# Two inverse-transform tiles issued ahead of the layer-norm wait in TensorE's program

## The chip, the cores and the metric

The kernel runs on one core of one Trainium2 chip. The metric is the device time of one execution in microseconds; the time before is the median of three runs. The engines are TensorE (PE; its weight loads are shown as PEld), VectorE (DVE), ScalarE (ACT), GpSimd (POOL) and SyncE (SP), each with a program of its own; they meet at semaphores only.

## What is computed

The input is a batch of 32 images with 48 channels of 56 x 56. A first layer is a window attention block with an MLP behind it. A second layer works on the 3136 tokens of each image: a layer norm, a mixer that goes through a Fourier transform over the tokens, another layer norm and a quantized feed-forward network. The part around the change is the mixer, cut here to what matters:

```
def _L1_attn_ref(x, w1, ..., w2, ...):               # x = _ln_t(t), tokens by 48 channels
    h = jnp.einsum('bnc,hc->bnh', x, w1)             # mixer_in, 96 channels
    h = jax.nn.relu(_bn(h, ...))
    X = jnp.fft.fft(h, axis=1, norm='ortho')         # dft1, then dft2 with twiddles
    xr = jax.nn.relu(X.real * rd - X.imag * idg + rb)
    xi = jax.nn.relu(X.imag * rd + X.real * idg + ib)
    y = jnp.fft.ifft(xr + 1j * xi, axis=1, norm='ortho').real
    o = jnp.einsum('bnh,ch->bnc', y, w2)             # done before the inverse transform
    return _bn(o, ...)                               # added to t
```

The kernel applies w2 (mixer_out) ahead of the inverse transform, which it splits in two steps: idft2 over one factor of the 3136 = 49 x 64 tokens and idft1, with twiddles, over the other.

## The kernel before, in words

Three parts follow each other: statistics of the input, window attention in 128 groups, and a part of rounds that takes the last two thirds of the time. The change lies in this last part. Images go through it two at a time, 16 pairs, with one image on partitions 0 to 63 and the other on 64 to 127. `rounds` calls `body(f, m, t)` on each engine with three different pairs: f in the front (MLP of the first layer, layer norm "A", mixer_in, dft1), m in the middle (dft2, gates, mixer_out, idft2, idft1) and t in the tail (layer norm "F", feed-forward, output). The calls are body(0, None, None), body(1, 0, None), fourteen with all three, body(None, 15, 14) and body(None, None, 15).

The order of work on each engine is written out by hand in its own `body`. TensorE's (line 1135) runs, per round: dft2 beside layer norm F; the MLP and feed-forward stretch, 9 steps of `mlp_up`, dft2, mixer_out, `ffn_down` and `mlp_down`; then the loop at line 1164, 9 steps of one idft2 tile (BESIDE_LN), one `centre` and, two steps behind, one `variance` of layer norm A; then the lines of the change; then dft1 (10 tiles) with one idft1 tile between each two (lines 1184 to 1188); then a wait for ScalarE's and VectorE's copies of dft1.

The pieces that the change touches or passes:

- `mixer_in(f, n)`, line 1041, 13 tiles of 5 columns, each of them 10 products (20 instructions, as each float32 product is two; the last tile has 4 columns). It reads `mixer_tokens` (`ln`), which VectorE writes in `layernorm` (line 1207) from ScalarE's two passes over the variance (lines 876 and 879). PE waits once for all of them, line 1173. ScalarE copies each tile through a Relu to `mixer_in` (`hm`, line 975), and PE waits once for all of these ahead of dft1, line 1180.
- `idft1(m, n)`, line 1096. It waits for VectorE's copies of idft2 (`z_s`, line 1280) when n is 0, and for its bank. Call n does the upper half of the partitions of tile n-1 and the lower half of tile n, so calls 0 and 1 hold the lower halves of tiles 0 and 1 and the upper half of tile 0: 30 products, 60 instructions. The calls n + 2 follow between dft1's tiles.
- VectorE's `residual(m, n)`, line 1288, adds idft1's tile n to `tokens_tail`. It stands in VectorE's order behind layer norm A; residual 0 also waits for GpSimd's copy of the tokens (`cp_s`, line 852).
- The PSUM banks are given out ahead of time by `bank_of`. Tiles 0 and 1 of idft1 are in banks 6 and 7, where dft2, mixer_out and idft2 tiles of the same pair lie before them; layer norm, mixer_in and dft1 use banks 0 to 5. `free` waits for the copy of the tile that was in a bank before.

All matmuls are recorded at line 1003, the helper `mm`.

Of the kernel before, what the change touches and what calls it, by code (L numbers as in the profile page):

```python
# [102 lines left out]
def build(nc, x, wpack, cpack, twiddles, out):  # L103
# [12 lines left out]
    with ctx:  # L116
# [26 lines left out]
        def c(name, p=slice(0, 128)):  # L143
            a, n = C_AT[name]
            return csb[p, a:a + n]
# [579 lines left out]
        with ExitStack() as part:  # L725
# [263 lines left out]
            def _(pe):  # L989
# [7 lines left out]
                def free(kind, idx):  # L997

                    s, rnd, ev = before(kind, idx)
                    pe.wait_ge(s.sem, s.done(rnd, ev))  # L1000

                def mm(dst, lhs, rhs, start=True, stop=True):
                    return nc.tensor.matmul(dst, lhs, rhs, start=start, stop=stop)  # L1003

                def mlp_up(f, k):

                    pe.wait_ge(xm_in[k % XR], 32 * (XR_N[k % XR] * f + k // XR + 1))
                    free("up", HB * k)
                    free("up", HB * k + 1)
                    for b in range(2):  # L1010
                        own = slice(64 * b, 64 * b + 64)
                        mm(bank_of["up", HB * k + b][:, 0:CH], w("w1", own)[:, 0:128], xmi[own, k % XR, :])\
                            .then_inc(up_ps.sem, 1)
                    free("up", HB * k + 2)
                    mm(bank_of["up", HB * k + 2][:, 0:CH], w("w1")[:, 128:256], xmi[:, k % XR, :])\
                        .then_inc(up_ps.sem, 1)
# [10 lines left out]
                def centre(ln, i, n, ready, tokens):  # L1027
                    if ready is None:
                        pe.wait_ge(c2_s.sem, c2_s.done(i))
                    else:  # L1030
                        pe.wait_ge(ready.sem, ready.done(i, n))
                    free("xc" + ln, n)
                    mm(bank_of["xc" + ln, n][:, 0:CH], c("cen"), tokens[:, n * CH:(n + 1) * CH])\
                        .then_inc(xc_ps[ln].sem, 1)

                def variance(ln, i, n):
                    pe.wait_ge(sq_s[ln].sem, sq_s[ln].done(i, n))
                    free("var" + ln, n)
                    mm(bank_of["var" + ln, n][:, 0:CH], c("avg"), sq[:, n % (LAG + 1), :]).then_inc(vr_ps[ln].sem, 1)
# [22 lines left out]
                def dft2(m, n):  # L1062

                    s, cnt = X_T[n]
                    free("x", n)
                    for r in range(cnt):
                        ins = mm(bank_of["x", n][0:MH, r * 2 * NJ:(r + 1) * 2 * NJ],
                                 fa[:, s + r, :], f2[:, (s + r) % K1, :])
                    ins.then_inc(x_ps.sem, 1)

                def mixer_out(m, n):

                    s, cnt = T_T[n]
                    free("t", n)
                    pe.wait_ge(g_s.sem, g_s.done(m, 2 * T_LAST[n] + 1))
                    for r in range(cnt):
                        tile, row = divmod(s + r, 4)
                        for ri in range(2):
                            ins = mm(bank_of["t", n][64 * ri:64 * ri + NJ, r * C:(r + 1) * C],
                                     g[:, tile % GR, row, ri, :], wa2[0:MH, :])  # L1080
                    ins.then_inc(t_ps.sem, 1)
# [14 lines left out]
                def idft1(m, n):  # L1096

                    if n == 0:
                        pe.wait_ge(z_s.sem, z_s.done(m))
                    if n < NY:  # L1100
                        free("y", n)
                    for r in range(Y_T[0][1]):
                        for b in range(2):
                            if 0 <= n - b < NY and r < Y_T[n - b][1]:
                                own = slice(64 * b, 64 * b + 64)
                                ins = mm(bank_of["y", n - b][64 * b:64 * b + C, r * NA:(r + 1) * NA],
                                         z[own, Y_T[n - b][0] + r, :], i2[own, Y_T[n - b][0] + r, :])
                                if b and r == Y_T[n - b][1] - 1:
                                    ins.then_inc(y_ps.sem, 1)

                def ffn_up(t, k):

                    for j in range(HB):
                        n = HB * k + j

                        s, _, ev = before("fup", n)
                        if s is ln_s["F"]:
                            pe.wait_ge(s.sem, s.done(t, max(ev, k)))
                        else:
                            pe.wait_ge(ln_s["F"].sem, ln_s["F"].done(t, k))  # L1120
                            free("fup", n)
                        pe.nop(nofuse=True)
                        mm(bank_of["fup", n][:, 0:CH], fw1q[:, 128 * j:128 * j + 128], xq[:, k, :])\
                            .then_inc(fu_ps.sem, 1)
# [10 lines left out]
                def body(f, m, t):  # L1135
                    live.update(front=f, mid=m, tail=t)
                    if m is not None:
                        dft2(m, 0)
                    for n in range(NCH + LAG):
                        if t is not None and n < NCH:  # L1140
                            centre("F", t, n, None, xb)
                        if m is not None and n + 1 < X1:
                            dft2(m, n + 1)
                        if t is not None and n >= LAG:
                            variance("F", t, n - LAG)
                        if m is not None:
                            for k in T_AFTER[n + 1] if n + 1 < X1 else ():
                                mixer_out(m, k)
                    if t is not None:
                        ffn_up(t, 0)  # L1150
                    for n in range(NCH + 2):
                        if t is not None and 0 < n < NCH:
                            ffn_up(t, n)
                        if f is not None and 0 < n <= NCH:
                            mlp_up(f, n - 1)
                        if m is not None and X1 + n < NX:
                            dft2(m, X1 + n)
                            for k in T_AFTER[X1 + n]:
                                mixer_out(m, k)
                        if t is not None and 0 < n <= NCH:  # L1160
                            ffn_down(t, n - 1)
                        if f is not None and n > 1:
                            mlp_down(f, n - 2)
                    for n in range(NCH + LAG):
                        if m is not None:
                            for kind, k in BESIDE_LN[n]:
                                (mixer_out if kind == "t" else idft2)(m, k)
                        if f is not None and n < NCH:
                            centre("A", f, n, x1_s, xa)
                        if f is not None and n >= LAG:  # L1170
                            variance("A", f, n - LAG)
                    if f is not None:
                        pe.wait_ge(ln_s["A"].sem, ln_s["A"].done(f))
                        for n in range(len(H_T)):
                            mixer_in(f, n)
                    if m is not None:
                        idft1(m, 0)
                        idft1(m, 1)
                    if f is not None:
                        pe.wait_ge(h_s.sem, h_s.done(f))  # L1180
                    if f is not None and m is not None:

                        pe.wait_ge(x_ps.sem, x_ps.done(m))
                    for n in range(len(A_T)):
                        if f is not None:
                            dft1(f, n)
                        if m is not None and n + 2 <= NY:
                            idft1(m, n + 2)
                    if f is not None:
                        pe.wait_ge(a_s.sem, a_s.done(f))  # L1190
                        pe.wait_ge(a2_s.sem, a2_s.done(f))
# [4 lines left out]
                pe.wait_ge(s_tw, 32)  # L1196
                pe.wait_ge(s_fold, 5)
                rounds(pe, body)

            @block.vector  # L1200
# [283 lines left out]
```

## Time and profile before

| | |
|---|---|
| median of 3 runs | 3092.44 us (3086.37 to 3093.13) |
| profiled execution, its own time | 3092.51 us |
| its span, first to last instruction | 3090.6 us |
| mean granted TensorE clock | 0.985 of full speed |
| busy: PE, ACT, DVE, POOL | 87%, 65%, 63%, 16% |

The span is what the profiler sees from the first to the last instruction; the device time has 1.9 us around it. "PEclk" is the granted clock as a share of the full 2.4 GHz. In rows in order of time, an entry joins like instructions that follow each other, gives start and length, their count behind the x, and in brackets the engine's idle time before them with what ended it.

### The profile page before, as it was taken

To read this page: it belongs to the slowest core of one execution; us is meant where nothing else is said; L and a number is where in the kernel's file an instruction comes from. 1 tells how busy PE (TensorE), PEld (TensorE's weight loads), DVE (VectorE), ACT (ScalarE), POOL (GpSimd) and SP (SyncE) were. 2 spreads that over 40 slices of the span, in tenths; PEclk is the share of its full clock that TensorE was granted. 3 is DMA by queue.
4 is the path that set the end of the run, shared out by engine and by line. 5 is a ranking of instruction groups with operands and counts; after the bars stand their busy time and mean duration, and the time that the engine had idled before them with its cause. 6 is when DMAs were issued, how large, how long until landed. Compare 5 with 4: busy or idle time off the path is not lost.

```text
span 3090.6 us, 133553 instructions
## 1 busy us (share of the span) xinstructions
PE 2695.6 (87%) x56874; PEld 1873.7 (61%) x56874; DVE 1940.6 (63%) x3440; ACT 2004.7 (65%) x4241; POOL 487.6 (16%) x624
## 2 busy tenths in 40 slices
PE   0199999999999688999899999999999999899986
PEld 0077777777777455664664755646646557466463
DVE  5578888888888633646546556465465564564656
ACT  0077777777777556657657667576586675764764
POOL 4022222222222200001011011010010110100102
PEclk9999999999999799999999999999999999999998
DMA  9722222222222100001001010010010100100001
GB/s 174 153 56 64 64 64 64 64 64 65 65 64 65 46 17 18 15 20 33 9 27 32 3 33 17 18 33 9 27 33 2 34 19 16 33 13 23 22 5 31
DMA packets 146423, 124.80 MB, mean 40 GB/s; under 512 B 106064, under 2 KB 139856, under 8 KB 144336
## 3 DMA queue, kind: packets, MB, share of 16 engines
q1 hardware_dynamic: 137648, 97.95, 13.9%
q0 software_dynamic: 8192, 19.28, 1.9%
q8 instruction: 233, 3.82, 0.5%
q10 hardware_dynamic: 288, 3.24, 0.3%
q14 instruction: 62, 0.51, 0.1%
HBM read 81.86 MB, written 38.54 MB: 39 GB/s over the span
## 4 chain that ended last, share of the span: by engine, by line
PE 40%; ACT 15%; DVE 6%; issue 4%; DVEq 0%; ACTq 0%; POOLq 0%; POOL 0%
PE bank L1003 40%; ACT var_rstd L876 3%; ACT gate_t L895 2%; ACT gate_u L899 2%; ACT gate_t L897 2%; ACT squares L868 2%; ACT gate_u L906 1%; ACT ffn_y L924 1%; DVE ffn_y L1267 1%; ACT mixer_out L916 1%; DVE gate_t L1228 1%; DVE gate_u L1231 1%; DVE ffn_hidden L1270 1%; DVE tokens_front L1259 1%; ACT mlp_hidden L862 1%
## 5 line engine op out<-in xcount | busy, mean ns | idle before, releaser
L843 POOL TENSOR_TENSOR out_chunk<-tokens_tail,ffn_o 128x448 f32<-128x448 f32 x112 | 117.9, 1052 | 1784.7 <-DVE ffn_o L1275 1784.7
L653 DVE TENSOR_REDUCE max<-bank 113x16 f32<-113x784 f32 x256 | 248.1, 969 | 66.1 <-PE bank L567 66.1
L1003 PE MATMUL bank<-xmid_chunk,weights 64*128 64x448 f32 (+1 forms) x672 | 232.0, 604 | 44.3 <-ACT ffn_o L929 17.3
L656 DVE TENSOR_TENSOR shifted<-bank,max 113x784 f32<-113x784 f32 x256 | 249.8, 976 | 32.8 <-DVE max L653 0.2
L489 ACT ACTIVATE probsT<-bank 113x392 f32<-113x392 f32 x512 | 228.3, 506 | 53.9 <-PE bank L583 53.9
L1003 PEld LDWEIGHTS bank<-forward_twiddles,dft 128*96 128x96 f32 x1600 | 196.3, 166 | 108.7 <-issue 57.9
L1226 DVE SCALAR_TENSOR_TENSOR gate_u<-bank,minus_rd,gate_t 96x256 f32<-96x256 f32 (+1 forms) x208 | 97.6, 469 | 251.7 <-ACT gate_u L899 246.0
L1003 PE MATMUL bank<-forward_twiddles,dft 128*96 128x128 f32 x1600 | 218.2, 280 | 24.0 <-DVE gate_t L1228 14.9
L567 PE MATMUL bank<-k,q 64*49 64x98 f32 x8192 | 202.6, 247 | 26.2 <-issue 25.5
L868 ACT ACTIVATE squares<-bank 128x448 f32<-128x448 f32 x224 | 121.4, 542 | 157.5 <-PE bank L1003 157.5
L567 PEld LDWEIGHTS bank<-k,q 64*49 64x49 f32 x8192 | 180.0, 121 | 67.6 <-issue 67.5
L1288 DVE SCALAR_TENSOR_TENSOR tokens_tail<-bank,bn_offset_col,tokens_tail 128x490 f32<-128x490 f32 (+1 forms) x112 | 76.4, 683 | 226.0 <-PE bank L1003 225.9
L449 POOL TENSOR_TENSOR x_mid_group<-proj_out,x_residual 128x392 f32<-128x392 f32 x128 | 129.6, 1012 | 555.2 <-DVE proj_out L677 553.3
L1003 PE MATMUL bank<-wa,mixer_tokens 128*49 128x96 f32 x4096 | 177.9, 251 | 43.5 <-DVE mixer_tokens L1207 43.5
L1003 PE MATMUL bank<-squares,constants 128*128 128x448 f32 x448 | 202.7, 546 | 12.3 <-ACT var_rstd L876 12.2
L981 ACT COPY dft<-bank 128x500 f32<-128x500 f32 x64 | 34.4, 537 | 272.5 <-PE bank L1003 270.6
L862 ACT ACTIVATE mlp_hidden<-bank 128x448 f32<-128x448 f32 x336 | 166.6, 549 | 68.2 <-PE bank L1003 67.9
L1003 PEld LDWEIGHTS bank<-wa,mixer_tokens 128*49 128x49 f32 x4096 | 174.7, 127 | 55.1 <-DVE mixer_tokens L1207 55.1
L1003 PE MATMUL bank<-mlp_hidden,weights 128*64 128x448 f32 (+1 forms) x672 | 204.3, 559 | 0.0
L1003 PE MATMUL bank<-constants,mixer_in 113*64 113x50 f32 x6144 | 201.2, 223 | 0.7 <-ACT mixer_in L975 0.7
L583 PE MATMUL bank<-constants,shifted 49*128 49x49 f32 x4096 | 179.8, 227 | 17.2 <-DVE shifted L656 2.1
L1003 PEld LDWEIGHTS bank<-constants,mixer_in 113*64 113x64 f32 x6144 | 187.8, 138 | 6.6 <-ACT mixer_in L975 0.9
(127 smaller groups left out, 5732.4 us busy)
## 6 DMA issues: line engine op xcount, KB each, us to landing
x_stats_in<-x_dram SPq DMA_DIRECT2D x32, 588.0 KB, 22.8
x_group<-x_dram SPq DMA_DIRECT2D x256, 73.5 KB, 2.5
x_residual<-x_dram SPq DMA_DIRECT2D x256, 73.5 KB, 1.9
x_mid<-x_mid_group POOLq DMA_DIRECT2D x256, 73.5 KB, 2.1
xmid_chunk<-x_mid SPq DMA_DIRECT2D x224, 84.0 KB, 2.1
out_dram<-out_chunk SPq DMA_DIRECT2D x224, 84.0 KB, 1.9
forward_twiddles<-twiddles_dram ACTq DMA_DIRECT2D x1, 1600.0 KB, 6.4
inverse_twiddles<-twiddles_dram ACTq DMA_DIRECT2D x1, 1568.0 KB, 10.3
```

What stands on the lines that cost most here:

```text
L449: nc.gpsimd.tensor_tensor(xm[:, o, :], xt[:, o, :], res[:, e, :], ALU.add)\
L489: nc.scalar.activation(pt[PROW, e, :, h2, b, :, :], T[h2][PROW, 0:2 * W4 * WT].rearrange("p (r w t) -> p r w t", r=2, w=W4), ACT.Exp, scal ...
L567: ins = nc.tensor.matmul(psum[64 * h2:64 * h2 + WT, 2 * b + r, n * 2 * WT:(n + 1) * 2 * WT], q[own, e, b, n, h2, :], k[own, e, b, n, :, :] ...
L583: ins = nc.tensor.transpose(T[h2][:, at:at + WT], p[rows, b, r, n, :, :].rearrange("p s t -> p (s t)"), c("ident", rows)[:, rows])
L653: nc.vector.tensor_reduce(top, src, AX.X, ALU.max).then_inc(mxs.sem, 1)
L656: nc.vector.tensor_tensor(p[PROW, b, :, :, :, 0:WT].rearrange("p r w s t -> p r (w s) t"), src, top.unsqueeze(3).to_broadcast([64 + WT, 2, ...
L843: nc.gpsimd.tensor_tensor(ob[:, k % 2, :], xb[:, tok], o16[:, k % 2, :], ALU.add)\
L862: nc.scalar.activation(hid[:, k % 2, j, :], bank_of["up", HB * k + j][:, 0:CH], ACT.Gelu)\
L868: nc.scalar.activation(sq[:, n % (LAG + 1), :], bank_of["xc" + ln, n][:, 0:CH], ACT.Square)\
L876: nc.scalar.activation(ve[:, n % 2, :], bank_of["var" + ln, n][:, 0:CH], ACT.Ln, bias=c("lneps"))\
L1003: return nc.tensor.matmul(dst, lhs, rhs, start=start, stop=stop)
L1226: nc.vector.scalar_tensor_tensor(tile(ur, 1), xi, nrd[own, :], tile(tr, 1), ALU.mult, ALU.add)\
```

## The change

In TensorE's program the two calls `idft1(m, 0)` and `idft1(m, 1)` stand ahead of the wait for layer norm A and `mixer_in`, where they stood behind them.

```diff
--- before
+++ after
@@ -1169,13 +1169,13 @@
                             centre("A", f, n, x1_s, xa)
                         if f is not None and n >= LAG:
                             variance("A", f, n - LAG)
+                    if m is not None:
+                        idft1(m, 0)
+                        idft1(m, 1)
                     if f is not None:
                         pe.wait_ge(ln_s["A"].sem, ln_s["A"].done(f))
                         for n in range(len(H_T)):
                             mixer_in(f, n)
-                    if m is not None:
-                        idft1(m, 0)
-                        idft1(m, 1)
                     if f is not None:
                         pe.wait_ge(h_s.sem, h_s.done(f))
                     if f is not None and m is not None:
```

## Rows read from the trace of the kernel before

**Rows 1.** The page: busy time of each engine; the chain's shares by engine.

```profile
PE 2695.6 (87%) x56874; PEld 1873.7 (61%) x56874; DVE 1940.6 (63%) x3440; ACT 2004.7 (65%) x4241; POOL 487.6 (16%) x624
...
PE 40%; ACT 15%; DVE 6%; issue 4%; DVEq 0%; ACTq 0%; POOLq 0%; POOL 0%
```

**Rows 2.** The chain that ended last, one round: start us, us, what.

```profile
1451.58 15.69 PE bank L1003 x406
...
1468.44 0.62 ACT var_rstd L876
...
1469.09 0.59 ACT var_rstd L879
...
1469.70 0.97 DVE mixer_tokens L1207
...
1470.71 30.51 PE bank L1003 x895
```

**Rows 3.** Order of time in the same round, all engines.

```profile
1466.23 1.77 PE L1003 MATMUL bank<-squares,constants 128*128 128x448 f32 x4
...
1467.49 0.68 DVE L1280 COPY idft<-bank 128x512 f32<-128x512 f32 x1
...
1468.57 2.09 DVE L1207 SCALAR_TENSOR_TENSOR mixer_tokens<-bank,constants,var_rstd 128x448 f32<-128x448 f32 x2 [0.39 <-ACT var_rstd L879]
...
1470.71 10.77 PE L1003 MATMUL bank<-wa,mixer_tokens 128*49 128x96 f32 x256 [2.71 <-DVE mixer_tokens L1207]
...
1480.87 1.15 ACT L975 ACTIVATE mixer_in<-bank 128x480 f32<-128x480 f32 x2 [0.23 <-PE bank L1003]
...
1481.41 2.00 PE L1003 MATMUL bank<-inverse_twiddles,idft 64*48 64x49 f32 x60
...
1483.34 1.37 PE L1003 MATMUL bank<-constants,mixer_in 113*64 113x50 f32 x40
1483.54 0.73 DVE L1288 SCALAR_TENSOR_TENSOR tokens_tail<-bank,bn_offset_col,tokens_tail 128x490 f32<-128x490 f32 x1 [12.88 <-PE bank L1003]
```

**Rows 4.** Order of time in the kernel's drain, the last idft2 copy and idft1.

```profile
3043.02 0.69 DVE L1280 COPY idft<-bank 128x512 f32<-128x512 f32 x1 [0.24 <-PE bank L1003]
...
3043.77 7.37 PE L1003 MATMUL bank<-inverse_twiddles,idft 64*48 64x49 f32 x256 [0.80 <-DVE idft L1280]
```

**Rows 5.** Order of time in the round without a pair in the middle.

```profile
1122.19 13.54 PE L1003 MATMUL bank<-wa,mixer_tokens 128*49 128x96 f32 x256 [2.87 <-DVE mixer_tokens L1207]
...
1136.39 11.31 PEld L1003 LDWEIGHTS bank<-constants,mixer_in 113*64 113x64 f32 x384 [0.86 <-ACT mixer_in L975]
1136.42 11.41 PE L1003 MATMUL bank<-constants,mixer_in 113*64 113x50 f32 x384 [0.69 <-ACT mixer_in L975]
```

**Rows 6.** GpSimd's last copy of that round, in order of time.

```profile
1446.30 0.56 POOL L852 COPY tokens_tail<-tokens_front 128x448 f32<-128x448 f32 x1
```

**Rows 7.** Stretches: us, busy of PE, PEld, DVE, ACT, POOL, then PEclk, DMA share, GB/s.

```profile
2575.70:2577.00 1.30, 1.30 (x16) 1.30 (x18) 0.00 (x0) 0.00 (x0) 0.00 (x0) 0.50 0.00 0
...
1481.41:1501.22 19.81, 19.81 (x642) 18.96 (x640) 8.77 (x13) 2.35 (x5) 0.00 (x0) 1.00 0.02 4
```

**Rows 8.** Stretches from one mixer_in start to the next, four of fourteen.

```profile
1225.17:1347.36 122.19, 112.85 (x1762) 73.83 (x1763) 68.02 (x140) 80.91 (x169) 11.68 (x14) 1.00 0.08 22
1347.36:1470.71 123.35, 114.52 (x1762) 74.97 (x1762) 68.12 (x140) 81.09 (x169) 11.77 (x14) 0.99 0.08 22
...
1592.89:1716.08 123.19, 114.55 (x1763) 74.79 (x1763) 68.03 (x140) 81.08 (x169) 11.68 (x14) 0.99 0.08 22
...
2575.70:2699.29 123.59, 114.28 (x1763) 75.16 (x1763) 68.04 (x140) 80.90 (x169) 11.68 (x14) 0.99 0.08 22
```

**Rows 9.** Order of time on PE in the MLP stretch of two rounds.

```profile
1532.37 1.02 PE L1003 MATMUL bank<-xmid_chunk,weights 64*128 64x448 f32 x4 [0.57 <-ACT mlp_hidden L862]
1534.62 1.02 PE L1003 MATMUL bank<-xmid_chunk,weights 128*128 128x448 f32 x2 [1.23 <-ACT ffn_o L929]
...
1656.81 1.68 PE L1003 MATMUL bank<-xmid_chunk,weights 128*128 128x448 f32 x2 [1.23 <-ACT ffn_o L929]
```

**Rows 10.** Order of time, mixer_in in one of the two longest rounds.

```profile
2575.70 12.17 PE L1003 MATMUL bank<-wa,mixer_tokens 128*49 128x96 f32 x256 [2.71 <-DVE mixer_tokens L1207]
```

## The prediction

> **What bounds the kernel now.** I read the page first, then the chain of work that ended last, then a stretch by stretch table with one stretch per round, and last the order of time around the moved tiles. The page has TensorE (PE) busy for 87% of the span, and PE holds 40% of the chain, ScalarE 15% and VectorE 6% [rows 1]. Which of them a change must relieve depends on the part of the round. Here the chain reads: 15.69 us of PE, then ScalarE's two passes over the last variance, then VectorE's last mixer_tokens, then 30.51 us of PE without a break [rows 2]. So ahead of mixer_in PE waits for a chain that runs through two other engines, and from mixer_in to the end of the round PE itself is the bound. Time taken from either stretch shortens the round.
>
> The gap is 2.71 us of idle PE, ended by VectorE at 1470.66 (1468.57 + 2.09), after which mixer_in starts at 1470.71 [rows 3]. It is 2.71 [rows 3, 10] in each of the 15 rounds that have both a pair f in the front and a pair m in the middle. Those are the rounds that the change touches: body(1, 0, None) and the fourteen after it. The body without m has no moved tiles, and the two without f have no mixer_in, so there the order stays.
>
> **What is moved.** idft1(m, 0) and idft1(m, 1): 60 PE instructions, issued from 1481.41 to 1483.34, 1.93 us, with their last product drained after 2.00 us [rows 3]. No DMA goes with them, no instruction is added or removed, and no queue but PE's changes order. They have two waits. One is for VectorE's last idft2 copy, which ends at 1468.17 (1467.49 + 0.68) and in VectorE's order stands ahead of the last two mixer_tokens [rows 3]. The other is for banks 6 and 7, which are freed by the same copies.
>
> **Step 1, the gap takes them.** After such a copy PE started 0.06 us later in the drain of the kernel (3043.02 + 0.69, start at 3043.77) [rows 4]. So I expect idft1 from 1468.23 to 1470.16, its last product out by 1470.23. mixer_in, due at 1470.71, still starts then: 0.48 us to spare. Cost in the gap: nothing; if that cover were gone each us of lateness would be a us of the round. Behind mixer_in 1.93 us of PE work disappears.
>
> **Step 2, what they hid there.** dft1 waits for ScalarE's last mixer_in Relu. That ends at 1482.02 (1480.87 + 1.15), while mixer_in's instructions end at 1481.41 [rows 3]. Today idft1 covers this; after the change PE must stand still. The one round without a pair in the middle shows this very sequence: mixer_in's products are out at 1135.73 (1122.19 + 13.54), so by the same 0.07 its issue ends at 1135.66, and dft1's first product starts at 1136.42 [rows 5]. New stall: 0.76 us. Bounds: 0.61, if PE started the instant ScalarE ends, and 0.86, the idle that the weight load shows there [rows 5]. I take 0.76, the same wait in the same kernel.
>
> Saving per round 1.93 - 0.76 = **1.17 us**, bounds 1.07 and 1.32. Over 15 rounds: 17.6 us (16.1 to 19.8).
>
> **Step 3, who else notices.** VectorE's residual(m, 0) can run at about 1470.7 in place of 1483.54; its other input, GpSimd's copy, was done at 1446.86 (1446.30 + 0.56) [rows 3, 6]. VectorE then only idles where residual(m, 0) was: the next dft copy waits for PE anyway. The dft1 and idft1 tiles behind are interleaved as before, PE without idle in all 19.81 us of that stretch [rows 7], so they only come earlier. What is late next is the same PE, then the next round's gates on ScalarE, all of which start from PE's dft2 and move with it. I price this at nothing, because all of them follow PE's end of the round.
>
> **Step 4, the clock.** The rounds are not alike [rows 8]. Of the fourteen from one mixer_in start to the next, six last 122.18 or 122.19 us, six 123.19 to 123.35, and two 123.58 and 123.59. The granted clock tells why: it is 1.00 in the short ones, and in the long ones PE is put to 0.50, the lower of its two levels (1.2 for 2.4 GHz), for one short dip. In the six it begins in the MLP stretch behind PE idles of 0.57 and 1.23 us: the same two instructions take 1.68 us in place of 1.02 [rows 9]. These six cost on average 1.09 us (their mean of 123.27 against 122.18). In the two it begins at the end of our gap: mixer_in takes 12.17 us there in place of 10.77, and the clock of its first 1.30 us reads 0.50 [rows 7, 10]. That is 1.40 each. The same gap and the same idles stand in rounds that keep 1.00, so whether a dip comes depends on where the round lies in time. After the change the gap holds 1.93 us of work, and the idle left is about 0.2 and 0.5 us before mixer_in and 0.7 behind it, less than the 1.23 us of the MLP stretch. I expect the two dips of 1.40 to go: 2.8 us. The other six I keep, since their stretch is unchanged.
>
> The Trainium skill (TensorE: Matmul & The Clock Gate, "Why this matters for your kernels") advises against idle gaps between bursts of matmuls, as they bring the clock down. That speaks for the change, and the trace agrees in two rounds of fifteen. The same page (Part 1) says that the monitor runs freely beside the program. By that rule a shorter round also moves the MLP stretch against the monitor, and its dips need not stay six; that is rival B.
>
> **The sum.** 17.6 + 2.8 = 20.4 us. The profiled execution took 3092.51 us, 1.9 more than its span of 3090.6, and the median of the three runs is 3092.44, so either base gives 3092.5 - 20.4 = **3072.1 us**, 0.66% less. A measurement of this kernel can tell about 0.2%, 6.2 us, from no change; the three runs themselves lie 6.8 us apart, more than the six dips cost together.
>
> **Rivals.**
> A. *idft1 comes late and pushes mixer_in.* Its place is the gap, its price the 1.93 us that would stand ahead of mixer_in plus the 0.76 us newly exposed behind it. If idft1 only got going once VectorE's last mixer_tokens were done, mixer_in would start 1.93 later, the old place would be 1.93 shorter, and the 0.76 would remain: 15 x 0.76 = 11.4 us slower, 3103.9. It decides from the point where idft1 starts later than 1469.95, 1.7 us after the copy it needs (then mixer_in is late by the 1.17 that is saved). Against it: the copy ends at 1468.17 in VectorE's fixed order, ahead of both remaining layer norm steps, and the drain shows a start 0.06 behind such a copy [rows 3, 4]. Halfway, with idft1 at 1469.4, mixer_in is 0.62 late, and 15 x 0.55 = 8.3 us are left beside the dips.
> B. *The dips are redistributed.* If the MLP stretch got a dip in all 15 rounds, nine more: 9 x 1.09 = 9.8 us back, 3081.9. If it got none, 6.5 us less, 3065.6. Both leave the sign. For it: the dips come and go with the phase of the round [rows 8], and the round gets 1.17 us shorter. A redistribution by more than four dips either way lies mostly within the range.
> C. *The gain is given back later.* If another engine or a transfer paced the round, the 17.6 would turn into waits behind dft1 and only the dips would be left, 3089.7, within 0.2%. Against it: the chain goes through the gap and through 30.51 us of unbroken PE [rows 2], VectorE idled 12.88 us before its residual and GpSimd was done 24 us before the gap's end [rows 3, 6].
>
> **Chances.** The forecast with its small variants: 0.64. B: 0.28. A in full: 0.03. C, or A in a form that leaves under 6.2 us: 0.05. Faster 0.92, same 0.05, slower 0.03. Range 3063 to 3080: the low end takes the saving at 1.32 a round (2.2 more) and no dip in the MLP stretch (6.5 more); the high end takes 1.07 (1.5 less) and six dips more (6.5). Wider ends would only serve A and C, together under 1 in 10.
>
> **What would show it.** In the changed profile: PE's idle before idft1's 60 instructions about 0.3 us and ended by VectorE's idft copy; idle before mixer_in's first instruction 0.4 to 0.5, still ended by mixer_tokens; mixer_in's start no more behind the last mixer_tokens than before; dft1 behind an idle of 0.7 ended by ScalarE's mixer_in; rounds of about 121.0 us at clock 1.00; no dip that starts at mixer_in. The prediction is wrong if mixer_in starts later against the variance products than now (step 1), if the idle before dft1 is well over 0.8 (step 2), if a new idle shows behind dft1 (step 3), or if long rounds are more or fewer than six (step 4).

## The result and the profile after

The changed kernel takes 3073.34 us in the median of five runs (3072.30 to 3082.93), against 3092.44 before (3086.37 to 3101.60): a ratio of 0.9947, 95% interval 0.9922 to 0.9973. Measured again beside other kernels it was 0.9925 (0.990 to 0.995). The forecast was 3072.1 us, in a range of 3063 to 3080. The profiled execution was one of the two long ones, 3082.14 us with a span of 3080.2; what makes it long lies ahead of all that was edited (last section).

Order of time in the changed kernel, around the gap of one round; the rows answer to [rows 3].

```profile
1473.56 1.77 PE L1003 MATMUL bank<-squares,constants 128*128 128x448 f32 x4
...
1474.82 0.69 DVE L1280 COPY idft<-bank 128x512 f32<-128x512 f32 x1
...
1475.56 2.00 PE L1003 MATMUL bank<-inverse_twiddles,idft 64*48 64x49 f32 x60 [0.23 <-DVE idft L1280]
...
1475.89 2.10 DVE L1207 SCALAR_TENSOR_TENSOR mixer_tokens<-bank,constants,var_rstd 128x448 f32<-128x448 f32 x2 [0.39 <-ACT var_rstd L879]
...
1477.90 0.73 DVE L1288 SCALAR_TENSOR_TENSOR tokens_tail<-bank,bn_offset_col,tokens_tail 128x490 f32<-128x490 f32 x1
...
1478.05 10.77 PE L1003 MATMUL bank<-wa,mixer_tokens 128*49 128x96 f32 x256 [0.49 <-DVE mixer_tokens L1207]
...
1488.20 1.15 ACT L975 ACTIVATE mixer_in<-bank 128x480 f32<-128x480 f32 x2 [0.23 <-PE bank L1003]
...
1489.50 1.37 PE L1003 MATMUL bank<-constants,mixer_in 113*64 113x50 f32 x40 [0.68 <-ACT mixer_in L975]
...
1490.91 0.68 DVE L1328 COPY dft<-bank 128x500 f32<-128x500 f32 x1 [12.28 <-PE bank L1003]
```

Count from the start of the last variance products, the first row. mixer_in starts 4.49 us later, and it was 4.48 before (1466.23 to 1470.71): the 60 instructions delay nothing. They start 0.05 us after the copy that they need (1474.82 + 0.69). The 12.88 us in which VectorE waited for its first residual are now 12.28 us in which it waits for dft1: its idle has moved from one side of the residual to the other, and costs nothing on either.

PE's waits in the whole span, changed kernel: who for whom, us in total, times, longest.

```profile
PE bank L1003 <- DVE mixer_tokens L1207: 12.1, 18, 2.9
...
PE bank L1003 <- ACT mixer_in L975: 10.9, 16, 0.7
...
PE bank L1003 <- DVE idft L1280: 4.2, 16, 0.8
```

The same three of the kernel before:

```profile
PE bank L1003 <- DVE mixer_tokens L1207: 45.3, 18, 2.9
...
PE bank L1003 <- DVE idft L1280: 0.8, 1, 0.8
...
PE bank L1003 <- ACT mixer_in L975: 0.7, 1, 0.7
```

This is the trade in three lines: 33.2 us of waiting for the layer norm go, 10.2 for the Relu and 3.4 for idft2's copy come, in 15 rounds. The difference, 19.6, is 2.2 more than the rounds win (15 x 1.16, next view). Each of the two new breaks in PE's work lets the last product's 0.07 us (1.93 us of issuing, 2.00 until it is out) count as work ahead of an idle, which is 2.1 us in 15 rounds, so idle alone overstates the gain.

Stretches from one mixer_in start to the next in the changed kernel, four of fourteen (columns as in [rows 7]):

```profile
1356.29:1478.05 121.76, 114.60 (x1762) 74.96 (x1763) 68.00 (x141) 81.08 (x169) 11.68 (x14) 0.99 0.08 22
1478.05:1599.07 121.02, 112.99 (x1762) 73.86 (x1763) 68.00 (x141) 80.88 (x169) 11.68 (x14) 1.00 0.08 22
1599.07:1721.09 122.02, 114.68 (x1762) 74.87 (x1763) 67.99 (x141) 81.10 (x169) 11.69 (x14) 0.99 0.08 22
1721.09:1842.11 121.02, 113.00 (x1762) 73.85 (x1762) 68.06 (x141) 80.91 (x169) 11.68 (x14) 1.00 0.08 22
```

A round at clock 1.00 lasts 121.02 or 121.03 us in place of 122.18 [rows 8]: 1.16 less. Six of the fourteen are longer, 121.76 to 122.14, each with one dip of the clock in the MLP stretch. No dip starts at mixer_in. In the fifteenth round dft1 starts 11.45 us behind mixer_in in place of 12.63, as in the others, but that gain is lost in what follows: from the last mixer_in start to the end it takes 146.1 us, for 145.5 before, and 144.9 in the second profile of the change.

### The profile page after: what moved, and what is told of

Its sections match the earlier page's. It is cut to its first block, busy times and chain, and to the rows that moved or that the text cites. A ratio compares the mean times of both kernels' runs of the same rounds, so it can differ in the third digit from the quotient of the medians.

```text
span 3080.2 us, 133553 instructions
## 1 busy us (share of the span) xinstructions
PE 2695.5 (88%) x56874; PEld 1872.1 (61%) x56874; DVE 1940.2 (63%) x3440; ACT 2004.8 (65%) x4241; POOL 487.5 (16%) x624
## 4 chain that ended last, share of the span: by engine, by line
PE 39%; ACT 16%; DVE 6%; issue 4%; DVEq 0%; ACTq 0%; POOLq 0%; POOL 0%
PE bank L1003 39%; ACT var_rstd L876 3%; ACT gate_t L895 2%; ACT gate_u L899 2%; ACT gate_t L897 2%; ACT squares L868 2%; ACT gate_u L906 1%; ACT ffn_y L924 1%; DVE ffn_y L1267 1%; ACT mixer_out L916 1%; DVE ffn_hidden L1270 1%; DVE gate_t L1228 1%; ACT mixer_in L975 1%; ACT var_rstd L879 1%; DVE gate_u L1231 1%
## 5 line engine op out<-in xcount | busy, mean ns | idle before, releaser
L1328 DVE COPY dft<-bank 128x500 f32<-128x500 f32 x96 | 65.2, 679 | 244.3 <-PE bank L1003 244.3
L1003 PEld LDWEIGHTS bank<-constants,mixer_in 113*64 113x64 f32 x6144 | 188.2, 138 | 18.6 <-ACT mixer_in L975 13.7
L924 ACT CAST ffn_y<-bank 128x448 f16<-128x448 f32 x336 | 157.1, 547 | 46.8 <-PE bank L1003 46.8
L1207 DVE SCALAR_TENSOR_TENSOR mixer_tokens<-bank,constants,var_rstd 128x448 f32<-128x448 f32 x112 | 110.8, 989 | 119.1 <-ACT var_rstd L879 117.3
```

The source lines that it names most:

```text
L924: nc.scalar.copy(y16[:, k % 2, j, :], bank_of["fup", n][:, 0:CH]).then_inc(y16_s.sem, 1)
L1207: ins = nc.vector.scalar_tensor_tensor(ln[:, :, CA * n:CA * n + CA], src.rearrange("p (a j) -> p j a", j=NJ), c("padone"), r.rearrange("p ...
```

## The experiments

In the table a clean round is one at clock 1.00; the mean round is the distance from the first to the last mixer_in start of the rounds with both pairs, over 14; dips are those of the profiled execution: those that start at the gap's end (in its last half us, in idft1 or in mixer_in), for 15 gaps, and those elsewhere, in the MLP stretch of the fourteen rounds. Ratios are to the kernel before on the same chip. The last row is the first profile of the kernel before.

| kernel | clean round | mean round | dips at the gap, elsewhere | median us | ratio (95%) |
|---|---|---|---|---|---|
| the change | 121.02 | 121.43 | 0, 6 | 3073.34 | 0.9947 (0.9922 to 0.9973) |
| change again | 121.07 | 121.34 | 0, 4 | 3069.44 | 0.9925 (0.990 to 0.995) |
| first call only | 121.35 | 122.24 | 7, 3 | 3082.24 | 0.9961 (0.9938 to 0.9983) |
| behind the norm's wait | 122.99 | 124.07 | 6, 5 | 3102.92 | 1.0037 (1.0018 to 1.0057) |
| behind the Relu's wait | 122.85 | 122.85 | 0, 0 | 3092.84 | 0.9993 (0.9966 to 1.002) |
| issued twice | 122.25 | 122.80 | 0, 7 | 3106.84 | 1.0032 (1.0016 to 1.0048) |
| third call as cover, banks moved | 120.13 | 120.40 | 0, 4 | 3053.11 | 0.9871 (0.9845 to 0.9898) |
| third call as cover | 120.36 | 120.66 | 0, 5 | 3059.99 | 0.9888 (0.9865 to 0.9911) |
| before | 122.18 | 122.85 | 2, 6 | 3092.44 | |

**Only the first call ahead.**

```diff
+                    if m is not None:
+                        idft1(m, 0)
                     if f is not None:
                         pe.wait_ge(ln_s["A"].sem, ln_s["A"].done(f))
                         for n in range(len(H_T)):
                             mixer_in(f, n)
                     if m is not None:
-                        idft1(m, 0)
                         idft1(m, 1)
```

> Only idft1(m, 0), 20 of the 60 instructions, goes ahead of the layer-norm wait; idft1(m, 1) stays behind mixer_in. Theory (the gain is PE work put into the gap, less the Relu wait laid bare): 20 instructions at 1.93 / 60 us each = 0.64 us leave the path, and the 1.29 us that stay still cover the 0.76 us wait for the last Relu, so a clean round lasts 122.18 - 0.64 = 121.54 us and 15 rounds save 9.6 us. Idle ahead of mixer_in about 0.2 before idft1 and 1.8 behind it, no idle before dft1. Rival (the gain came from VectorE's residual(m, 0), which can run 13 us earlier): residual(m, 0) needs idft1(m, 1) too, stays late, and the round stays at 122.18. Dips at the start of mixer_in may still come, as one idle of 1.8 us is left.

The clean round is 121.35 us, 0.83 less than before where 0.64 was expected, and residual(m, 0) stays late (after 11.98 us of idle), so the rival falls: the gain comes from PE work in the gap. Order of time on PE; the last row is from a round in which the clock dips:

```profile
1585.21 1.10 PE L1003 MATMUL bank<-inverse_twiddles,idft 64*48 64x49 f32 x20 [0.22 <-DVE idft L1281]
...
1587.69 10.77 PE L1003 MATMUL bank<-wa,mixer_tokens 128*49 128x96 f32 x256 [1.39 <-DVE mixer_tokens L1208]
...
1598.39 1.10 PE L1003 MATMUL bank<-inverse_twiddles,idft 64*48 64x49 f32 x40
...
1830.39 12.42 PE L1003 MATMUL bank<-wa,mixer_tokens 128*49 128x96 f32 x256 [1.39 <-DVE mixer_tokens L1208]
```

The size was off because the instructions are not alike: 20 of call 0, all on the lower half of the partitions, take 1.10 us, as long as the 40 of call 1, which alternate between the halves. Call 1 issues in 1.04 us (1598.39 to 1599.43), so call 0 is about 1.93 - 1.04 = 0.89 us of the work, not a third of it. And nothing idles in front of dft1: call 1 covers the Relu alone. The dips did not go. Seven rounds dip at the start of mixer_in, and those with no other dip last 123.00 us, 1.65 more than a clean one. With one idle of 1.39 us and half-height products ahead of it, the clock still falls.

**Both calls in front of mixer_in, but behind the norm's wait.**

```diff
+                    if f is not None:
+                        pe.wait_ge(ln_s["A"].sem, ln_s["A"].done(f))
                     if m is not None:
                         idft1(m, 0)
                         idft1(m, 1)
                     if f is not None:
-                        pe.wait_ge(ln_s["A"].sem, ln_s["A"].done(f))
                         for n in range(len(H_T)):
                             mixer_in(f, n)
```

> Both calls ahead of mixer_in, as in the change, but behind PE's wait for the layer norm: rival A of the prediction made true. Theory: the gap stays 2.71 us, mixer_in starts 1.93 later, the same 1.93 is gone behind it, and the wait for the last Relu is bare: a clean round of 122.18 + 0.76 = 122.94 us, 15 x 0.76 = 11.4 us slower than before. Rival (it is the order behind mixer_in that helps, not the gap): the time is that of the changed kernel, 121.02 a round.

Order of time on PE:

```profile
1817.44 1.77 PE L1003 MATMUL bank<-squares,constants 128*128 128x448 f32 x4
1821.92 2.00 PE L1003 MATMUL bank<-inverse_twiddles,idft 64*48 64x49 f32 x60 [2.71 <-DVE mixer_tokens L1208]
1823.86 12.42 PE L1003 MATMUL bank<-wa,mixer_tokens 128*49 128x96 f32 x256
1836.96 1.37 PE L1003 MATMUL bank<-constants,mixer_in 113*64 113x50 f32 x40 [0.68 <-ACT mixer_in L975]
```

The clean round is 122.99, for 122.94 expected: the gap is whole again and the Relu is bare. From here to the change only the side of the wait differs, and that is worth 1.97 us a round, the whole of the 1.93. Rival A's mechanism is real and costs 0.81 us a round for the 0.76 that it was priced at; the change simply does not trigger it. The kernel as a whole is 0.37% slower. In the profiled execution its dips are worse than before: six rounds dip at the gap's end, in two of them idft1 itself takes 3.50 us for 2.00. That execution has the lowest mean clock of the ten, 0.980; over the ten it is 0.984, as over the 29 runs of the kernel before on that chip, so its dips do not stand for the others.

**Both calls behind the Relu's wait.**

```diff
-                    if m is not None:
-                        idft1(m, 0)
-                        idft1(m, 1)
                     if f is not None:
                         pe.wait_ge(h_s.sem, h_s.done(f))
+                    if m is not None:
+                        idft1(m, 0)
+                        idft1(m, 1)
```

> The gap as before; the two calls stand behind PE's wait for the last Relu in place of ahead of it. Theory: only the covered wait is laid bare, 0.76 us between the end of mixer_in's instructions and the next PE instruction, a clean round of 122.94 us and 11.4 us slower than before. Rival (the bare wait is paid back behind dft1, where ScalarE's and VectorE's copies would have been waited for anyway): a round of 122.18, no slower than before.

Order of time on PE:

```profile
1614.54 2.00 PE L1003 MATMUL bank<-inverse_twiddles,idft 64*48 64x49 f32 x60 [0.59 <-ACT mixer_in L975]
```

Fourteen of fourteen rounds last 122.84 or 122.85 us: 0.67 more than a clean round before. So the bare wait costs what was said, less 0.09, since idft1 gets going 0.1 us sooner behind a wait than dft1 does (idle 0.59 for 0.68). It is not paid back behind dft1. Yet the kernel is not slower: 0.9993 with an interval that holds 1 and does not reach the 1.0037 forecast. The profile says where the 9.4 us went. Not one of its rounds dips, where the kernel before had eight dips worth 9.4 us, and both cover the same fourteen rounds in 1719.9 us. The ten runs bear it out: their mean clock lies between 0.987 and 0.991 (mean 0.989), that of the 29 runs of the kernel before on the same chip between 0.981 and 0.987 (mean 0.984). So the price of the step was right, the forecast of the time was not, and the clock made up the difference.

**The calls issued twice.**

```diff
+                    if m is not None:
+                        idft1(m, 0, False)
+                        idft1(m, 1, False)
                     if f is not None:
                         pe.wait_ge(ln_s["A"].sem, ln_s["A"].done(f))
                         for n in range(len(H_T)):
                             mixer_in(f, n)
                     if m is not None:
                         idft1(m, 0)
                         idft1(m, 1)
```

With False a call leaves out the signal to VectorE, so that only the calls in the old place release it. The definition of idft1, which takes the new argument, is left out here.

> The kernel before, with the 60 instructions issued twice: once in the gap without their signal, and again in their old place. Theory: work put into the gap costs nothing, so a clean round stays at 122.18 us although PE does 1.93 us more; only the last round but one, which has no gap, gets about 2 us longer. And no dip of the clock starts at mixer_in in any round, since what is left idle there is 0.2 and 0.5 us. Rival (the copies delay mixer_in, or the gap is needed for something on PE): a clean round of 122.7 to 124.1. Rival on the clock (the dips at mixer_in have nothing to do with the gap): some of the 15 rounds still dip there.

Order of time on PE:

```profile
1599.90 1.77 PE L1003 MATMUL bank<-squares,constants 128*128 128x448 f32 x4
1601.89 2.00 PE L1003 MATMUL bank<-inverse_twiddles,idft 64*48 64x49 f32 x60 [0.22 <-DVE idft L1283]
1604.39 10.77 PE L1003 MATMUL bank<-wa,mixer_tokens 128*49 128x96 f32 x256 [0.50 <-DVE mixer_tokens L1210]
1615.09 2.00 PE L1003 MATMUL bank<-inverse_twiddles,idft 64*48 64x49 f32 x60
```

Here the gap's capacity is measured alone: 60 instructions more, and a clean round of 122.25 us, 0.07 more than without them; mixer_in starts 4.49 us behind the variance products, as ever. And with the gap filled no dip starts at it in 15 rounds. Yet the median is 0.32% higher, 9.4 us, clear of no change, where some 2 us were expected, and this is only half explained. From the last mixer_in start to the end it takes 150.4 us, for 145.5 and 145.8 in the two profiles of the kernel before. Some 2 us of that is the copy, which has no gap to go into there. The rest goes with the clock: it is low in three stretches of the last pair's round in place of one, and the kernel with one call ahead, which has no copy, has the same three and takes 149.8 us, 1.65 of them for a dip at its mixer_in. The other half of the 9.4 us stays open; the mean clock of the ten runs, 0.983 against 0.985 for the 23 runs of the kernel before, points to more dips in them.

**A third call as cover for the Relu.** The change leaves PE still for 0.68 us ahead of dft1. Another idft1 call fits there, if its bank is free. Against the changed kernel:

```diff
                         for n in range(len(H_T)):
                             mixer_in(f, n)
+                    if m is not None:
+                        idft1(m, 2)
                     if f is not None:
                         pe.wait_ge(h_s.sem, h_s.done(f))
...
-                        if m is not None and n + 2 <= NY:
+                        if m is not None and 2 < n + 2 <= NY:
                             idft1(m, n + 2)
...
-            side += [("h", n, h_s, n, "front", n % 6) for n in range(len(H_T))]
+            side += [("h", n, h_s, n, "front", (n + 1) % 6) for n in range(len(H_T))]
```

> The change, and idft1(m, 2) (40 instructions, 1.04 us) taken from between dft1's first two tiles and put behind mixer_in, ahead of the wait for the last Relu, with mixer_in's tiles on banks shifted by one so that its bank is free by then. Theory: it covers the 0.76 us wait whole, since it lasts longer: no idle before dft1, a clean round of 121.02 - 0.76 = 120.26 us, 11.4 us less than the changed kernel, about 3061 to 3064. Rival (two dft1 tiles in a row make VectorE or ScalarE late further on): the idle moves behind dft1 and the round stays near 121.0.

Order of time on ScalarE and PE:

```profile
1590.41 1.15 ACT L975 ACTIVATE mixer_in<-bank 128x480 f32<-128x480 f32 x2 [0.23 <-PE bank L1003]
1590.95 1.10 PE L1003 MATMUL bank<-inverse_twiddles,idft 64*48 64x49 f32 x40
1591.99 2.54 PE L1003 MATMUL bank<-constants,mixer_in 113*64 113x50 f32 x80
```

The idle ahead of dft1 is gone, and a clean round lasts 120.13 us, 0.89 less than the change. That is 0.13 more than the 0.76 expected: two dft1 tiles in a row issue in 2.47 us (1591.99 to 1594.46), while apart they take 1.30 each. With 3053.1 us this is the fastest kernel of the study, 1.3% under the one before. Without the last edit the call must wait for a Relu:

> As the kernel before this one with idft1(m, 2) behind mixer_in, but with the banks as they were, so that idft1(m, 2) must first wait for the Relu of mixer_in's last tile but one, which ends 0.49 us ahead of the last. Theory: PE idles about 0.2 us, then the 1.04 us of idft1(m, 2) cover the rest; a clean round lies between the 120.13 of the kernel with moved banks and the changed kernel's 121.02, at about 120.35 (0.2 more than 120.13). Rival (the bank shift and not the cover made that kernel fast): 121.0.

Order of time, PE's weight loads, in this kernel:

```profile
1601.54 0.98 PEld L1003 LDWEIGHTS bank<-inverse_twiddles,idft 64*48 64x48 f32 x40 [0.30 <-ACT mixer_in L975]
```

120.36, as expected: most of the win is the cover, and the bank adds 0.23 a round.

**The change and the kernel before, again.**

> The changed kernel again, for its ratio beside the others and for a second profile. Theory: clean rounds of 121.02 us again and no dip that starts at mixer_in; the dips of the MLP stretch number anything from 2 to 9, as the round's phase is new. Rival (the changed kernel's profile was lucky): a dip at mixer_in in one round of seven or so, as before.

> The kernel before, looked at again. Theory: clean rounds of 122.18 us as before and, since the dips depend on where in time a round lies, other rounds that dip, at the same two places (the MLP stretch, about 1.1 us each, and the start of mixer_in, about 1.4); the stretch ahead of the first mixer_in start differs by up to 10 us from the first profile, with the loads of the statistics part. Rival (the dips belong to fixed rounds): the same rounds dip.

The changed kernel kept its rounds (121.07 clean, 0.05 more), had four dips in the MLP stretch in place of six, and none at mixer_in. Of the kernel before one expectation missed, and its rival held: the dips fell in the very same eight rounds, 13.7 us later, and the mean round was 122.85 again. It is not so of every kernel. Counted from the first round with both pairs, the dips of the change fell in rounds 1, 2, 4, 8, 9 and 11 the first time and in 1, 5, 6 and 8 the second.

## Why the prediction was right

- **Bound.** PE waits through ScalarE and VectorE for the norm, and is itself the bound behind it. Right: what filled the gap (twice issued) cost a clean round 0.07 us, what left the stretch behind it (the change) shortened the round.
- **Step 1, the gap takes the 60 instructions.** Right: start 0.05 us after the copy (0.06 forecast), 0.49 us to spare (0.48), mixer_in not delayed.
- **Step 2, the Relu laid bare.** Right: idle 0.68, which with the 0.07 of the last product makes 0.75 for the 0.76 forecast, and 1.16 us saved per round where 1.17 was forecast, 17.4 us in 15 rounds for 17.6. The pair-less round of the kernel before showed the exact sequence. Such a round at the edge of a loop is a good price list for a reorder in its middle.
- **Step 3, nobody else notices.** Right: no new idle behind dft1, VectorE's residual merely changes sides.
- **Step 4, the clock.** Right in kind, off in size. The two dips at mixer_in went: in the five profiles of kernels that fill the gap so there are none at 75 gaps, and at the 75 of the five whose gap stays open or half open there are 17 (2, 2, 7, 6 and 0). The 0 is the kernel behind the Relu's wait, which has the gap of 2.71 us whole, so an open gap allows a dip and does not always bring it. The other six stayed six in the first profile, and only their size fell, from 1.09 to 0.95 us on average. That count is luck: the second profile has four, which by the prediction's own sign (more or fewer than six) is a miss of this step. Over the fourteen rounds 16.2 us are clean gain (14 x 1.16) and 3.6 are dips (9.4 to 5.7), for 2.8 forecast.
- **Rival A** costs about what it was priced at, once made true, and doesn't occur. (The point from which it decides is put 1.7 us after the copy; by its own figures, 1469.95 less 1468.17, it is 1.8.) **Rival B**: the dips in the MLP stretch do move, four in the second profile of the change for six in the first; the time stays within the range. **Rival C**: in the rounds nothing was given back.

The agreement of the median with the forecast to 1.2 us is partly luck. The runs of the kernel before span 3075 to 3106 us over all measurements, and the profiled execution of the change was 9 us over its median. What is firm is the clean round.

## What to carry to other kernels

When an engine waits at a point where it has independent work a few lines further on, move that work ahead of the wait, and then look at what it had been hiding in its old place: the gain is the work moved less the wait laid bare, and the next piece of work may cover that too, if its buffer is free. Price both from a round of the same trace that lacks the moved work. And compare rounds at full clock before comparing times: a round's loss of 0.67 us was cancelled here by dips of the clock that went with it.

## What the runs showed of the hardware

**The clock can undo a round's loss.** The kernel before has clean rounds of 122.18 us and a mean of 122.85; the one behind the Relu's wait has 122.85 in every round and no dip. The longer round ran as fast, and the mean clock over ten runs was higher (0.989 for 0.984). That the dips hold the shorter round at that mean is a guess from these two; no run tried it by varying the length alone. Stretches of the kernel with one call ahead, where a dip begins at the gap's end (PEclk is the third number from the right):

```profile
1830.39:1831.20 0.81, 0.81 (x20) 0.81 (x22) 0.00 (x0) 0.00 (x0) 0.00 (x0) 0.99 0.00 0
1831.40:1834.60 3.20, 3.20 (x44) 3.20 (x42) 0.00 (x0) 1.26 (x2) 0.00 (x0) 0.50 0.02 5
```

It falls 0.8 us or so into mixer_in, while PE is fully busy, so it is hardly what PE does at that moment that brings the fall; the nearest idle is the 1.39 us before mixer_in. Nor is there one place for it: over the seven rounds it falls between 0.53 and 0.89 us into mixer_in, and in the two of the kernel before 0.48 and 0.49 us ahead of it, inside the gap. The same idle of 1.39 us stands in eight more rounds, whose clock stays up there. This agrees with the Trainium skill (TensorE: Matmul & The Clock Gate, Part 1), by which the monitor judges what has been, on a beat of its own.

**Half-height products are twice as fast when they alternate.** In the kernel with one call ahead, 20 instructions on one half of the partitions take as long as 40 that alternate between the halves, 1.10 us.

**The scatter of the profiled executions comes mostly from the first part.** PE's wait for the input's statistics, ahead of all that was edited, in the first profile of the kernel before, in the change, and in the kernel behind the norm's wait:

```profile
PE bank L217 <- DVE mean_var L202: 135.9, 2, 129.8
```

```profile
PE bank L217 <- DVE mean_var L202: 146.6, 2, 139.8
```

```profile
PE bank L217 <- DVE mean_var L202: 118.4, 2, 112.3
```

In ten profiles its longer piece lies between 112.3 and 143.9 us, though every edit lies behind it. PE waits there for VectorE's statistics, and VectorE for the loads of the input. What VectorE waited for them in the first 200 us, in the same three kernels (total, times, longest):

```profile
DVE x_stats L349 <- DMA x_stats_in<-x_dram: 54.5, 15, 10.0
```

```profile
DVE x_stats L349 <- DMA x_stats_in<-x_dram: 64.6, 16, 10.5
```

```profile
DVE x_stats L349 <- DMA x_stats_in<-x_dram: 37.1, 15, 10.0
```

So the loads are 10.1 us later in the first profile of the change than in that of the kernel before, and PE's wait is 10.0 longer. That is why the two spans differ by 10.4 us although the fourteen rounds differ by 19.9: the first of them starts 9.0 us later against the span's start (1234.15 for 1225.17), and 0.5 are lost behind the last. In the second profile of the change PE's wait is 125.2, and the span 3063.4 us. Why the loads take longer in one execution than in another stays open. The scatter is wider than the effect under study, and the stretch between two marks of the same trace (here mixer_in starts) is free of it.
